# Flamingo block on eight cores: the first halves of two wv chunks issued by ScalarE, ctx's chunks whole by SyncE, small loads behind tanh, orders remade

## The chip, the cores and the metric

One Trainium2 chip, all eight cores, one element of the batch on each; nothing is exchanged between them. The metric is device microseconds of the slowest core. Engines: PE (TensorE: matmuls, transposes), DVE (VectorE), ACT (ScalarE), POOL (GpSimd), SP (SyncE, which only issues loads and stores). SP and ACT each have a DMA queue of their own; the page names them q1 (SP) and q10 (ACT).

## The reference

A gated cross-attention and a feed-forward with ternary weights, both added to x with a tanh gate. Per core x is 224 x 512, ctx 750 x 384; 16 heads of 64; hidden width 2048.

```
xn = layernorm(x)
q, k, v = xn @ Wq, ctx @ Wk, ctx @ Wv              # 512 -> 1024, 384 -> 1024, 384 -> 1024
x = x + tanh(g_xattn) * (softmax(q k^T / 8) v @ Wo + bo)
h = bitlinear(layernorm(x), w_fc) + gate * (xn2 @ v^T @ fast_b^T @ u^T)
x = x + tanh(g_ffn) * bitlinear(relu(h)^2, w_proj)
bitlinear(x, w): scale = mean |w| per row; x @ (clip(round(w / scale), -1, 1) * scale)^T
```

## The kernel before

Every engine has a list of steps written out by hand in the table ORDER, and runs it from first to last. A step is a kind with numbers (V.4.1, K.2.0, rows.3). In the list of the tensor engine `@n` is the PSUM bank that the step takes. Waits come from the code of each kind, not from the list: a step waits on semaphores of the steps and loads that it reads, and a step that takes a bank waits until the bank's last holder has been read out.

The steps that matter here:

- Loads by SP, in the order of its list: ctx.0 to ctx.2 (ctx transposed, three chunks of 128 rows and 750 columns, 375 KB each); wv.d.half (chunk d of wv, columns 0 to 511 or 512 to 1023, 256 KB each); x; wk.0 to wk.2 and wq.0 to wq.3 (512 KB each); bo (a broadcast to 128 partitions, 256 KB); rows.0 to rows.7 (w_fc, then w_proj, 1 MB each). ctx.0 is loaded in two pieces: its first 250 columns under the chunk's semaphore, the other 500 as the step `rest` under s_rest. Further down the list stand u, the copies of Q and K, the transposes T.0 to T.7 of the ternary weights, wo and the stores.
- ACT, before its list begins, issues five loads: the scalars g_xattn, g_ffn and gate, each broadcast to 128 partitions (4 bytes each), and then v_low and fast_b_t. Its first step, tanh.0, waits for the three scalars.
- PE first runs AWAKE = 30 matmuls of 128 x 128 that compute nothing of use, after the identity is ready. Then the V steps: V.n.d multiplies 125 keys (c = n // 2) of chunk d of ctx with 512 columns (half = n % 2) of chunk d of wv, all in fp32; three d's make one V. Twelve n's times three d's are 36 steps. V.n.0 needs ctx.0 (from n = 4 on, the rest too) and wv.0.half.
- Between the V steps stand the transposes X.0 to X.3 of the normalised x, and G.ctx_wk and G.wq, which spread the maxima of ctx and wk, or of wq, over the partitions. G.ctx_wk waits for DVE's amax.wk; the cuts of ctx and wk into fp16 halves (steps cut, on ACT and DVE) wait for its result.
- Then come Q and K (projections per pair of heads), M (scores for the row maximum), R, S (scores), A (attention times values), from P.0.0 on the output projection, and F and Y, the two layers of the feed-forward.
- DVE: bo.0 multiplies the broadcast bo by tanh(g_xattn); POOL's residual.0 adds it to x. copies.0 reads fast_b; FB.0 on PE reads v_low and what copies.0 made. sum.i on ACT reads rows.i; rowscale.i, tern.i, round.i and trim.i make the ternary weights of it.

## Time and profile before

| | us |
|---|---|
| median of three runs | 207.48 (206.81 to 208.66) |
| profiled execution, its own time | 207.34 |
| its span, on core 4, the slowest | 205.6 |
| spans of the eight cores | 201.8 to 205.6 |

The busy shares on the slowest core are PE 95%, DVE 66%, ACT 57% and POOL 36%. A row of a timeline gives start, duration, engine, line, operation, out<-in and a count; in square brackets the idle time before it and what ended it. A matmul's duration runs over its successor's start, so the pace is start to start. "To landing" is from the issue to the semaphore.

### The profile page before, as it was taken

The page shows a single profiled execution, that of the slowest core. Times are in us where ns is not written, and L with a number is a line of the kernel's source. Part 1 is how long each engine was busy: PE and PEld are TensorE (multiplying, and loading weights), DVE is VectorE, ACT ScalarE, POOL GpSimd, SP SyncE. Part 2 cuts the span into 40 slices and gives each one's busy share as a digit, 9 for nine tenths or more (in the row PEclk, how much of TensorE's full clock was granted, in tenths as well). Part 3 has the DMA queues.
Part 4 walks back from the last instruction along what each step waited for, and adds up shares of the span by engine and source line. Part 5 has one row for each costly group of instructions (what it writes and reads, how often), then busy time and mean ns, then how long its engine had stood idle before and what let it go on. Part 6 is the DMA issues. An engine that isn't in the chain of part 4 may idle for free.

```text
span 205.6 us, 3754 instructions; the slowest of 8 cores (201.8 to 205.6 us)
## 1 busy us (share of the span) xinstructions
PE 195.3 (95%) x1298; PEld 145.0 (71%) x1298; DVE 136.3 (66%) x274; ACT 117.8 (57%) x268; POOL 74.7 (36%) x81
## 2 busy tenths in 40 slices
...
DMA packets 29107, 24.67 MB, mean 120 GB/s; under 512 B 20064, under 2 KB 23104, under 8 KB 28576
## 3 DMA queue, kind: packets, MB, share of 16 engines
...
q10 hardware_dynamic: 496, 0.04, 0.2%
...
HBM read 17.77 MB, written 0.46 MB: 89 GB/s over the span
## 4 chain that ended last, share of the span: by engine, by line
PE 83%; DVE 8%; DMA 3%; issue 3%; POOL 2%; SPq 0%; DVEq 0%
PE ps L1094 17%; PE ps L1016 16%; PE ps L1035 7%; PE ps L1180 7%; PE ps L1116 7%; PE ps L971 6%; PE ps L1050 5%; PE ps L1076 5%; PE ps L1077 4%; DMA proj_t<-in_wv 3%; PE ps L1025 2%; DVE keys_a L843 2%; POOL rows L445 2%; PE ps L1056 2%; DVE vals L472 1%
## 5 line engine op out<-in xcount | busy, mean ns | idle before, releaser
L1094 PE MATMUL ps<-e_room,vals 125*128 125x224 f32 x192 | 42.0, 355 | 0.0
L1016 PE MATMUL ps<-proj_t,e_room 128*125 128x512 f32 x72 | 35.2, 639 | 2.1 <-DMA proj_t<-in_wv 2.1
L853 DVE TENSOR_REDUCE row_max<-ps 112x1 bf16<-112x750 f32 x32 | 29.9, 933 | 10.4 <-PE ps L1050 9.7
L1094 PEld LDWEIGHTS ps<-e_room,vals 125*128 125x128 f32 x192 | 34.6, 190 | 1.7 <-issue 0.7
L707 ACT ACTIVATE e_room<-ps,score_scale 125x448 f32<-125x448 f32 x48 | 28.9, 630 | 10.2 <-issue 4.9
L445 POOL TENSOR_SCALAR rows<-rows,fc_inv 128x512 f32<-128x512 f32 (+1 forms) x20 | 20.9, 1064 | 36.0 <-DVE fc_inv L866 36.0
L1016 PEld LDWEIGHTS ps<-proj_t,e_room 128*125 128x125 f32 x72 | 14.1, 202 | 18.4 <-issue 18.3
L1035 PE MATMUL ps<-ctx_s,wk_s 128*128 128x375 f16 x144 | 25.0, 323 | 0.5 <-DVE keys_a L843 0.5
L613 POOL TENSOR_TENSOR early<-early,den 128x224 f32<-128x224 f32 x7 | 9.1, 1306 | 37.6 <-DVE den L857 37.6
L616 POOL TENSOR_TENSOR vals<-ctx_s,vals 128x224 f16<-128x224 f32 x16 | 9.7, 630 | 32.4 <-DVE vals L947 32.4
L1076 PE MATMUL ps<-q_a,keys_a 128*125 128x224 f16 x96 | 21.4, 263 | 0.0
L1077 PE MATMUL ps<-q_b,keys_b 96*125 96x224 f16 x96 | 21.1, 260 | 0.0
L1035 PEld LDWEIGHTS ps<-ctx_s,wk_s 128*128 128x128 f16 x144 | 13.9, 98 | 9.0 <-DVE keys_a L843 0.8
L857 DVE RECIPROCAL den<-den 128x224 f32<-128x224 f32 x8 | 12.4, 1547 | 10.1 <-ACT early L718 10.1
L843 DVE SCALAR_TENSOR_TENSOR keys_a<-ps,keys_a 64x375 f16<-64x375 f32 x32 | 17.5, 548 | 1.2 <-ACT keys_a L651 0.6
L600 POOL TENSOR_SCALAR tern<-rows 128x2048 f16<-128x2048 f32 x8 | 16.5, 2066 | 3.8 <-DMA fc_t<-tern 2.6
L651 ACT ACTIVATE keys_a<-ps 64x375 f16<-64x375 f32 x32 | 15.3, 479 | 4.2 <-PE ps L1035 2.7
L1050 PE MATMUL ps<-keys_a,q_a 128*112 128x375 f16 x64 | 15.8, 328 | 1.3 <-DVE row_max L853 0.7
L727 ACT ACTIVATE vals<-ps,relu_scale 128x112 f32<-128x112 f32 x32 | 9.3, 352 | 11.7 <-issue 6.5
L971 PE MATMUL ps<-ctx_s,fc_t 128*128 128x112 f16 x256 | 15.4, 213 | 0.0
L1180 PE MATMUL ps<-proj_t,vals 128*112 128x256 f16 (+1 forms) x96 | 15.4, 308 | 0.0
L971 PEld LDWEIGHTS ps<-ctx_s,fc_t 128*128 128x128 f16 x256 | 14.4, 98 | 1.0
...
## 6 DMA issues: line engine op xcount, KB each, us to landing
...
proj_t<-in_wv SPq DMA_DIRECT2D x6, 256.0 KB, 10.7
...
```

What stands on the lines that cost most here:

```text
L445: last = eng.tensor_scalar(part, part, inv, ROUND, ALU.mult, ALU.add)
L707: a.activation(e32[:, i % 2, b, :], ps[0:KT, S_BANK + (SBANKS * i + b) % S_RING, 0:2 * NQ], ACT.Exp, scale=score_scale[0:KT, :]).then_inc( ...
L843: last = v.scalar_tensor_tensor(out=keys_a[DH:P, slot, hh, cols], in0=ps[hh * DH:(hh + 1) * DH, bank_of[step], 0:KH], scalar=2.0 ** KV_EXP ...
L853: v.tensor_reduce(row_max[:, i % 2, t:t + 1], ps[0:SUB, M_BANK:M_BANK + 2, 0:KH], AX.XY, ALU.max).then_inc(done, 1)
L971: mm(hidden(n, k), fc_t[:, j, d, :], xT[:, half, d, tile(n // UNITS)], start=(half == 0 and d == 0), stop=False)
L1016: last = mm(ps[0:KT, bank_of["V", i, 0], :], ctx32[:, d * NK + c * KT:d * NK + (c + 1) * KT], wv32[:, d * INNER + half * D:d * INNER + (ha ...
L1035: last = mm(bank[:, 0:KH], wk_s[:, wh, d, i * P:(i + 1) * P], ctx_s[:, xh, d, step[2] * KH:(step[2] + 1) * KH], start=(k == 0), stop=(k == ...
L1050: last = mm(ps[0:SUB, M_BANK + half, 0:KH], q_a[:, i, t * SUB:(t + 1) * SUB], keys_a[:, slot, i % 2, half * KH:(half + 1) * KH], start=Tru ...
L1076: mm(dst, keys_a[:, slot, i % 2, keys], q_a[:, i, :], start=True, stop=False)
L1077: last = mm(dst, keys_b[:, slot, i % 2, keys], q_b[:, i, :], start=False, stop=True)
L1094: last = mm(ps[:, A_BANK, 0:NQ], vals[0:KT, c * PAIRS * 3 * DH + cols.start: c * PAIRS * 3 * DH + cols.stop], e32[:, i % 2, b, k * NQ:(k + ...
L1180: last = mm(ps[0:SUB, place, cols], r_s[:, j, half, tile(s)], proj_t[:, j, cols], start=(j == 0 and half == 0), stop=(j == HCH - 1 and hal ...
```

## The change

- ACT, before its list, issues the first halves of wv's chunks 0 and 1 (steps wv.0.0 and wv.1.0 leave SP's list) and then the three scalars. v_low and fast_b_t are issued by ACT right behind the tanh.
- ctx.0 is one load of 375 KB; the step `rest`, its semaphore and the waits on it are gone.
- The orders of all engines are written anew with the same steps. SP's: bo.0 goes from behind wq to between wv.1.1 and wv.2.1, and rows.0 from before wq.0 to behind wq.3. DVE's: bo.0 goes from behind K.0.0 to before amax.wk. POOL's: residual.0 right behind norm.0. PE's: banks and order of V, X and Q differ; V.3.2, V.1.1 and V.1.2 come among the Q and K steps; Q.5 and Q.1 are the first Q steps; later stages are permuted too.

```diff
--- before.py
+++ after.py
@@ -52,7 +52,6 @@
-FIRST_COLS = 2 * KT
@@ -114,64 +113,64 @@
     "sync": """
-        ctx.0 wv.0.0 rest.0 ctx.1 wv.1.0 ctx.2 wv.2.0 x.0 wk.0 wk.1 wk.2 wv.0.1 wv.1.1 wv.2.1 rows.0 wq.0 wq.1
-        wq.2 wq.3 bo.0 rows.1 rows.2 u.0 Q.1 Q.0 K.0.0 rows.3 K.2.1 K.2.0 T.0 K.1.0 K.0.1 rows.4 T.1 Q.5 Q.6 Q.3
...
+        ctx.0 ctx.1 ctx.2 wv.2.0 x.0 wk.0 wk.1 wk.2 wv.0.1 wv.1.1 bo.0 wv.2.1 wq.0 wq.1
+        wq.2 wq.3 rows.0 rows.1 rows.2 u.0 K.1.1 Q.0 rows.3 Q.4 K.0.0 K.0.1 Q.5 K.1.0 rows.4 Q.3 T.0 Q.7 Q.1
...
     "gpsimd": """
-        norm.0 tern.0 tern.1 trim.0 trim.1 residual.0 tern.2 tern.3 tern.4 umake.0 trim.2 mul.0 trim.3 trim.4
...
+        norm.0 residual.0 tern.0 tern.1 trim.0 trim.1 tern.2 tern.3 umake.0 trim.2 tern.4 mul.0 trim.3 tern.5
...
     "scalar": """
-        tanh.0 peak.ctx.2 V.0 V.10 V.6 peak.wk.1 V.2 V.4 X.0 X.3 X.2 cut.ctx.0 cut.ctx.2 cut.ctx.1 cut.wk.2
-        cut.wk.0 cut.wk.1 peak.wq.1 peak.wq.3 X.1 sum.0 V.8 sum.1 Q.1 Q.0 K.0.0 sum.2 K.2.1 K.0.1 Q.2 K.2.0 Q.4
...
+        tanh.0 peak.ctx.2 V.4 V.8 V.10 peak.wk.1 V.6 V.0 V.2 X.0 X.2 cut.wk.2 cut.wk.1 cut.ctx.1 cut.ctx.2
+        cut.wk.0 peak.wq.1 cut.ctx.0 X.1 peak.wq.3 X.3 sum.0 sum.1 K.1.1 Q.0 sum.2 K.0.1 Q.1 Q.4 Q.5 K.0.0 K.1.0
...
     "vector": """
-        peak.ctx.0 peak.ctx.1 amax.ctx norm.0 peak.wk.0 peak.wk.2 copies.0 amax.wk G.ctx_wk cut.ctx.0 cut.ctx.2
-        peak.wq.0 cut.wk.2 cut.wk.0 peak.wq.2 cut.wk.1 amax.wq V.5 cut.ctx.1 V.11 V.7 rowscale.0 V.3 G.wq V.9
-        score.0 rowscale.1 round.0 Q.0 Q.1 round.1 K.0.0 bo.0 K.2.1 K.0.1 Q.2 K.2.0 Q.4 M.0.0 K.1.0 M.0.1 V.1
...
+        peak.ctx.0 peak.ctx.1 amax.ctx norm.0 peak.wk.0 peak.wk.2 bo.0 amax.wk copies.0 G.ctx_wk peak.wq.0
+        cut.wk.2 cut.wk.1 cut.ctx.1 V.9 peak.wq.2 V.11 cut.ctx.2 cut.ctx.0 amax.wq cut.wk.0 V.7 V.5 rowscale.0
+        G.wq score.0 rowscale.1 round.0 Q.0 K.1.1 round.1 rowscale.2 V.3 K.0.1 Q.1 Q.4 K.0.0 K.1.0 K.2.0 M.0.0
...
     "tensor": """
-        V.2.0@0 V.6.0@1 V.10.0@2 V.4.0@3 V.8.0@4 V.0.0@5 V.0.1 V.10.1 V.4.1 V.0.2 V.10.2 V.6.1 V.6.2 V.2.1 V.2.2
-        V.4.2 V.8.1 V.5.0@0 V.7.0@1 X.0@2 V.11.0@3 X.3@2 X.2@5 G.ctx_wk@6 V.9.0@2 V.11.1 V.11.2 V.1.0@5 V.7.1
-        V.3.0@6 V.5.1 V.8.2 V.5.2 V.9.1 V.9.2 X.1@7 V.3.1 V.3.2 G.wq@7 V.7.2 Q.0@0 Q.1@3 K.2.0@1 K.0.0@4 K.0.1@2
-        K.2.1@6 K.1.1@0 Q.2@3 Q.4@4 K.1.0@6 M.0.0 Q.6@7 V.1.1 M.0.1 V.1.2 Q.5@1 M.1.0 R.0@4 Q.3@5 M.1.1 S.0.0
...
+        V.4.0@0 V.6.0@1 V.0.0@2 V.10.0@3 V.8.0@4 V.2.0@5 V.8.1 V.0.1 V.6.1 V.4.1 V.4.2 V.8.2 V.10.1 V.10.2 V.6.2
+        V.0.2 V.2.1 V.2.2 V.5.0@0 V.1.0@1 X.0@2 V.9.0@3 G.ctx_wk@2 X.2@4 V.11.0@5 V.11.1 V.5.1 V.9.1 V.9.2
+        V.3.0@2 X.1@4 V.5.2 X.3@6 V.11.2 V.3.1 V.7.0@3 V.7.1 V.7.2 Q.5@4 Q.1@5 G.wq@0 K.1.1@3 Q.0@6 K.0.1@0
+        K.2.0@7 Q.4@6 V.3.2 K.0.0@3 K.1.0@2 Q.3@0 Q.7@5 M.0.0 V.1.1 V.1.2 M.0.1 Q.6@6 FB.0@0 R.0@1 M.1.0 K.2.1@5
...
@@ -507,11 +505,6 @@
-                elif kind == "ctx" and i == 0:
-
-                    sp.dma_start(ctx32[:, 0:FIRST_COLS], ctx_t[0:P, 0:FIRST_COLS]).then_inc(s_in[kind][0], 16)
-                elif kind == "rest":
-                    sp.dma_start(ctx32[:, FIRST_COLS:NK], ctx_t[0:P, FIRST_COLS:NK]).then_inc(s_rest, 16)
@@ -618,10 +611,11 @@
             a = nc.scalar
+
+            for d in range(2):
+                act.dma_start(wv32[:, d * INNER:d * INNER + D], wv[d * P:(d + 1) * P, 0:D]).then_inc(s_in["wv"][2 * d], 16)
             for n, gg in enumerate((g_xattn, g_ffn, gate)):
                 act.dma_start(scal[:, n:n + 1], gg.to_broadcast([P, 1])).then_inc(s_small, 16)
-            act.dma_start(v32, v_low).then_inc(s_lowrank, 16)
-            act.dma_start(fbt[:], fast_b_t).then_inc(s_lowrank, 16)
@@ -629,6 +623,8 @@
                     a.activation(tanh_g[:], scal[:, 0:2], ACT.Tanh).then_inc(done, 1)
+                    act.dma_start(v32, v_low).then_inc(s_lowrank, 16)
+                    act.dma_start(fbt[:], fast_b_t).then_inc(s_lowrank, 16)
...
@@ -1010,8 +1002,6 @@
                     pe.wait_ge(s_in["ctx"][d], 16)
-                    if d == 0 and c * KT >= FIRST_COLS:
-                        pe.wait_ge(s_rest, 16)
```

## Rows read from the trace of the kernel before

**Rows 1.** The page, part 1: busy us (share of the span) and instructions, core 4.
```profile
PE 195.3 (95%) x1298; PEld 145.0 (71%) x1298; DVE 136.3 (66%) x274; ACT 117.8 (57%) x268; POOL 74.7 (36%) x81
```

**Rows 2.** PE's waits on core 4: us in total, times, longest us.
```profile
PE ps L1016 <- DMA proj_t<-in_wv: 2.1, 1, 2.1
```

**Rows 3.** Stretches of core 4: length; busy us (count) of PE, PEld, DVE, ACT, POOL.
```profile
41.90:61.60 19.70, 17.94 (x98) 12.81 (x97) 18.01 (x39) 17.12 (x45) 12.55 (x12) 1.00 0.45 99
61.60:108.00 46.40, 46.40 (x310) 38.35 (x310) 42.66 (x86) 34.28 (x66) 29.79 (x31) 1.00 0.75 197
```

**Rows 4.** Timeline of core 4's first microseconds: start, us, engine, line.
```profile
0.80 0.39 ACTq L622 DMA_DIRECT2D scal<-in_g_xattn  x1
...
1.28 0.42 SPq L508 DMA_DIRECT2D proj_t<-in_wv  x1
...
2.43 3.38 PE L964 MATMUL ps<-ident 128*128 128x128 f16 x30 [2.43 <-DVE ident_b L740]
...
11.75 0.83 ACT L671 ACTIVATE ctx_s<-e_room 128x750 f16<-128x750 f32 x1 [3.25 <-DMA e_room<-in_ctx_t]
```

**Rows 5.** First V records: timelines of cores 4, 2, 0, 1; records counted, core 4.
```profile
7.94 19.50 PE L1016 MATMUL ps<-proj_t,e_room 128*125 128x512 f32 x38 [2.13 <-DMA proj_t<-in_wv]
...
7.23 16.71 PE L1016 MATMUL ps<-proj_t,e_room 128*125 128x512 f32 x38 [1.42 <-DMA proj_t<-in_wv]
...
7.33 18.59 PE L1016 MATMUL ps<-proj_t,e_room 128*125 128x512 f32 x38 [1.52 <-DMA proj_t<-in_wv]
...
7.99 1.09 PE L1016 MATMUL ps<-proj_t,e_room 128*125 128x512 f32 x2 [2.18 <-DMA proj_t<-in_wv]
...
7.90:13.90 6.00, 5.96 (x7) 2.43 (x8) 1.00 1.03 329
13.90:19.90 6.00, 6.00 (x15) 2.63 (x14) 1.00 1.00 293
```

**Rows 6.** Loads of core 4 by time of issue: KB, us to landing.
```profile
e_room<-in_ctx_t SPq DMA_DIRECT2D x1, 125.0 KB, 3.5
scal<-in_g_xattn ACTq DMA_DIRECT2D x1, 0.5 KB, 3.4
...
proj_t<-in_wv SPq DMA_DIRECT2D x1, 256.0 KB, 6.5
```

**Rows 7.** Stretches of core 4; the last two figures are DMA share and GB/s.
```profile
2.00:3.50 1.50, 1.07 (x11) 1.07 (x12) 0.36 (x2) 0.05 (x1) 1.06 (x1) 1.00 0.30 80
3.50:5.50 2.00, 2.00 (x21) 2.00 (x20) 0.00 (x0) 1.23 (x1) 2.00 (x1) 1.00 0.16 31
5.50:7.00 1.50, 0.31 (x3) 0.04 (x1) 0.00 (x0) 0.00 (x0) 1.44 (x2) 1.00 0.82 174
7.00:8.00 1.00, 0.06 (x1) 0.09 (x1) 0.00 (x0) 0.00 (x0) 1.00 (x1) 1.00 0.98 331
```

**Rows 8.** Core 4: bo and wv.0.1, KB and us to landing; bo's issue; sum.0.
```profile
proj_t<-in_bo SPq DMA_DIRECT2D x1, 256.0 KB, 16.8
...
proj_t<-in_wv SPq DMA_DIRECT2D x1, 256.0 KB, 13.1
...
17.13 2.20 SPq L505 DMA_DIRECT2D proj_t<-in_bo  x1
...
39.33 0.62 ACT L683 ACTIVATE waste<-rows 128x512 f16<-128x512 f32 x1
```

**Rows 9.** Chain that ended last, core 4: bo.0, halves of K, Q on DVE; Q, K on PE.
```profile
54.08 1.09 DVE proj_t L811
...
55.20 0.54 DVE keys_a L843
...
57.94 0.46 DVE q_b L834
...
62.96 1.51 PE ps L1025 x8
...
76.58 1.44 PE ps L1035 x9
```

More of the change, by code:

```diff
@@ L139 @@
+        relu.15 relu.13 square.13 relu.14 square.14 square.15
     """,
     "vector": """
[L141 to L144 removed]
```

78 lines of the change are left out of this document (36 added, 42 removed).

## The prediction

> **What bounds the kernel now.** I read the page's busy line first: TensorE (PE) is busy 195.3 of 205.6 us, VectorE 66%, ScalarE 57% [rows 1]. So the question is where PE's other 10.3 us lie. The first timeline and the view of PE's waits give 2.43 us before its first instruction [rows 4] and 2.1 us for the first wv chunk, its longest wait once it runs [rows 2]. By stretches, PE is idle for 1.76 us between 41.9 and 61.6 and for nothing between 61.6 and 108 [rows 3]. From the first V matmul on, PE's own work in order is nearly all of the time; other engines count only if they make PE wait.
>
> Two things at the front are not PE's work. The 30 wake-up matmuls run from 2.43 to 5.81, then PE sits until 7.94, when wv's first half chunk has landed (issued 1.28, 6.5 us to landing) [rows 4, 6]. And the first V matmuls run slowly: core 4 starts only 7 records between 7.9 and 13.9, and 15 in the next 6 us [rows 5]. In those first 6 us a record takes about 0.85 us, later 0.43: the lower of the two levels of TensorE's clock, 1.2 against 2.4 GHz, although the clock column prints 1.00 there. (A V step is two records, 72 records for 36 steps.)
>
> How much this decides is seen by comparing cores. From each core's span take the start of the first V matmul and the length of its first 38 records: core 4, 205.6 - 7.94 - 19.50 = 178.2; core 2, 201.8 - 7.23 - 16.71 = 177.9; core 0, 203.8 - 7.33 - 18.59 = 177.9 [rows 5]. All that follows costs 178 us on each of these three, and the slowest core is the one that starts late and stays slow longest.
>
> **What the change does there.** Beside SyncE's loads run today ScalarE's three broadcasts, and the first of either land together: g_xattn 3.4 us after its issue, the first piece of ctx.0 3.5. wv.0.0, the second load on its queue, needs 6.5 [rows 6]. Between 3.5 and 5.5 us the DMA engines are busy for a sixth of the time and move 31 GB/s, though two large loads are issued and waiting; the full rate, 331 GB/s, comes only from 7 us on [rows 7]. After the change the first pair is wv.0.0 (issued at about 0.8 by ScalarE) with ctx.0 whole, the second wv.1.0 with ctx.1, and the broadcasts come behind.
>
> When does the first pair land? Lower bound: as today's first pair, 3.5 us after 0.81, so 4.3. The two hold 375 + 256 = 631 KB where that pair held 125.5; at 331 GB/s 631 KB take 1.95 us, and from the first movement at 2.0 that ends at about 4.0, so both routes fit 4.3 to 5. Upper bound: the rate is set by bytes and ramps as it does now. Today's stretches move 1.5 us x 80 + 2.0 x 31 + 1.5 x 174 = 443 KB by 7.0, and 331 more by 8.0; 631 KB, 646 thousand bytes, are reached at 7.6. Today's first pair and wv.0.0, 390 thousand bytes, are reached at 6.7 and land at 7.8; with the same 1.1 the landing is 8.7. I take 5, since the empty stretch of 3.5 to 5.5 speaks against a limit by bytes. PE is then free at 5.81 and V starts at about 5.85: minus 2.09 us.
>
> The Trainium skill, DMA: Bandwidth & Descriptors, "Issuing engines are not separate DMA queues", speaks against this: loads of all issuers share the same 16 engines, and a second issuer saves only the time of issuing. By that sentence wv.0.0 would gain the 0.48 us between the issue at 1.28 and 0.80; it is a rival below. The trace bears it out in so far as one load's speed hangs on what stands beside it.
>
> **The clock.** With no gap the wake-up matmuls lead straight into V. At the higher level 38 records take 16.3 us (38 x 0.43). What the lower level costs today is what they take beyond that: 3.2 us on core 4, 2.3 on core 0, 0.4 on core 2, after PE had stood idle for 2.13, 1.52 and 1.42 us [rows 5]. Core 1's first pair of records took 1.09 us, where two slow ones need over 1.7; there the wake-up had raised the clock before V began [rows 5]. So the wake-up is not for nothing, and the idle time behind it is what separates it from V. Without that time I expect at the slowest core neither core 4's 3.2 nor core 2's 0.4: I take 1.1, nearer to core 2, an estimate between these rows and no more. The 38 records then take 17.4 instead of 19.50: minus 2.1 us. Bounds: nothing (19.5), and 16.3 (minus 3.2).
>
> **The small moves.** ctx.0 in one piece: SyncE saves three issues of 0.4 us or more [rows 4]; later loads move up by up to the two microseconds that are now empty. I count nothing for it. Its cost, 250 KB more ahead of the first matmul, is in the landing above; the second semaphore wait vanishes. v_low and fast_b go behind tanh: two issues, of about 0.4 us each as g_xattn's was, more if the queue is full. Behind them on ScalarE is peak.ctx.2, before which the engine idles 3.25 us today [rows 4]. Price 0; without that cover 0.8, and still not on PE's path until amax.wk.
>
> rows.0 goes behind all of wq. It then has ahead of it what bo.0 has today, which lands at 17.13 + 16.8 = 33.9 [rows 8]. Its reader sum.0 starts at 39.33 today [rows 8], about 35.4 after a shift of 3.9, so 1.5 us are left even if no load speeds up; wq arrives earlier. Price 0.
>
> bo.0 goes ahead: VectorE now does its 1.09 us before amax.wk [rows 8, 9], and PE's G.ctx_wk waits for that with all of PE behind it. PE reaches it after 21 V steps: 5.85 + 17.4 + 2 x 0.86 + 0.2 for X.0 = 25.2. bo.0 is issued at about 9.5; with its neighbours' 13.1 us it lands at 22.6, amax.wk is done at 23.9, 1.3 us of cover. With the 16.8 that bo.0 needs now it lands at 26.3 and PE stalls 2.4 us [rows 8, 9].
>
> The remade orders. Between 41.9 and 61.6 VectorE is busy 18.0 of 19.7 us and PE waits for it [rows 3]; an earlier V helps only if VectorE's chain moves too. That chain hangs on G.ctx_wk's result, hence on PE, and moves with it, by some 3.7 us. From there to M.0.0 the new order holds the same peaks, cuts, five V copies and two rounds, loses bo.0 (1.09) and one Q (0.9), and gains one K (1.1) and a rowscale of two tiny instructions, for which I put 0.4: 0.5 us shorter [rows 9]. Meanwhile PE has ahead of M.0.1, at which it waited at 61.6, one Q more (1.51), one K less (1.44) [rows 9] and V.1.2 (two records, 0.86): 0.9 us more to fill its wait. So the stage keeps pace; at best its 1.76 us of idle time vanish. For all later stages I take no change: PE is full there, the multiset of its steps is the same, and VectorE has 8% free between 61.6 and 108 [rows 3]. Bounds for all of it: -1.8 and +2.4.
>
> **Sum.** The profiled execution took 207.34 us, span 205.6 plus 1.74 around it. 205.6 - 2.09 - 2.1 = 201.4, plus 1.74 = 203.2. The median of the runs is 207.48, 0.14 above the profiled one, so I leave it at 203.2.
>
> **Rivals.**
> A, as above, 203.2, own range 201.3 to 204.8: 0.58.
> B, V pays for the lower clock what it pays now: only 2.09 is won, 205.2. For it: core 0, idle for 1.52 us only, still paid 2.3. Against: core 2, idle for 1.42, paid 0.4. 0.13.
> C, bo.0 lands late and PE stalls at G.ctx_wk up to 2.4 us, or as much is lost at another place of the remade orders: 205.6 at most. Against: the loads start earlier. 0.13.
> D, the change does not do what it says: only the issue is saved, 0.48 us, and V starts at 7.46 with the slow stretch as now: 206.9. 0.05.
> E, the other side: the first movement is limited by bytes, ctx.0 whole lands at 8.7, V starts 0.8 later: 208.1. It decides from a landing later than 7.94 on. For it: core 4 moved 174 GB/s from 5.5 to 7.0 with the engines 82% busy [rows 7]. 0.05.
> F, VectorE's or ScalarE's chain in the heads falls behind PE, since the stage of 41.9 to 61.6 has only 1.7 us of slack: each microsecond costs one; beyond 4.2 us slower than now, beyond 6.3 slower by over 1%. Nothing in the counts above shows it. 0.06.
>
> Range 201.3 to 206.2: it takes in A, B, C, and -1.8 for the orders, and leaves out D, E and F, 0.16. A measurement here can tell about 1%, that is 205.4 and 209.6. Faster by over 1%: A, 0.08 of B, 0.09 of C, 0.75; slower: 0.04, of F; within 1%: 0.21.
>
> **What would show it.** Right: the first V record at 5.8 to 6.0, with wv.0.0 and ctx.0 landed before; the first 38 records in 16.3 to 17.8 us; span less start less those still about 178 on each core; the spread between cores under 2 us. Wrong: a PE wait for ctx or wv beyond 5.85 (D, E); 19 us or more for the 38 records (B); a PE wait before G.ctx_wk's matmul (C); over 2 us of PE idle before the first scores or among the heads (F).

## The result, and the profile after

| | before | after |
|---|---|---|
| median of the comparable runs, us | 207.5 | 205.3 |
| ratio after / before | | 0.9897 (95%: 0.9867 to 0.9927) |
| mean span of the cores in the profiled run, us | 204.2 | 202.0 |

The change wins 1.03%, 2.1 us; 4.2 were forecast. Executions in which the cores of one die, or of both, ran at a granted clock of 0.86 throughout took about 20 us longer (22 of 87 of the kernel before, 5 of 16 of the kernel after in this comparison, all 39 of small_late, small_late2, awake60, best_a, both, both_split and late_split); they, and one run of the kernel after at 207.61, are in no ratio, and such cores are in no table or reading of spans.

First the spans. In the profiled run of the kernel after, six cores can be compared (us, and mean granted clock):

```profile
core 0: 200.6 us, clock 0.998
core 1: 203.0 us, clock 0.999
core 2: 202.9 us, clock 1.000
core 3: 201.6 us, clock 0.998
...
core 6: 200.8 us, clock 1.000
core 7: 203.2 us, clock 1.000
```

Next the wake-up and the first V records, from the timelines of cores 0, 1, 2, 3, 6 and 7 in this order (start, us, count; in brackets the idle time before). They answer to [rows 4] and [rows 5]:

```profile
5.95 17.43 PE L1006 MATMUL ps<-proj_t,e_room 128*125 128x512 f32 x40 [0.41 <-DMA e_room<-in_ctx_t]
...
6.63 19.86 PE L1006 MATMUL ps<-proj_t,e_room 128*125 128x512 f32 x40 [0.82 <-DMA e_room<-in_ctx_t]
...
2.43 3.38 PE L956 MATMUL ps<-ident 128*128 128x128 f16 x30 [2.43 <-DVE ident_b L734]
7.93 17.43 PE L1006 MATMUL ps<-proj_t,e_room 128*125 128x512 f32 x40 [2.12 <-DMA e_room<-in_ctx_t]
...
5.88 17.50 PE L1006 MATMUL ps<-proj_t,e_room 128*125 128x512 f32 x40
...
5.61 17.71 PE L1006 MATMUL ps<-proj_t,e_room 128*125 128x512 f32 x40
...
6.95 17.43 PE L1006 MATMUL ps<-proj_t,e_room 128*125 128x512 f32 x40 [1.36 <-DMA e_room<-in_ctx_t]
```

The group now has 40 records, not 38, so 17.43 is all at the fast pace (40 x 0.43 = 17.2). V starts at 5.6 on one core and at 7.9 on another, and where it waits in this run it waits for ctx.0, no longer for wv. In some of the variants below that issue the same two loads first (issue_only, bo_behind, after_late) it is wv.0.0 that comes last; either of the pair can be the late one.

To see where the 2.1 us come from, each core's span is cut as in the prediction: start of V, the time from there to the end of the 38th record, and the remainder. Means over the comparable cores, with the smallest and the largest:

| | span | start of V | 38 records | remainder | cores |
|---|---|---|---|---|---|
| before | 204.15 | 7.73 (7.2 to 8.2) | 18.28 (16.5 to 19.3) | 178.1 (177.8 to 178.4) | 8 |
| after | 202.02 | 6.49 (5.6 to 7.9) | 16.87 (16.4 to 18.8) | 178.6 (177.5 to 179.8) | 6 |
| difference | -2.13 | -1.24 | -1.41 | +0.5 | |

(Records counted by their starts plus 0.43 for the last: this is why core 4 before has 19.34 here and 19.50 in [rows 5].) The three columns answer to the three terms of the sum: -2.09, -2.1 and 0. The time is that of the slowest core, and of the six the three slowest are nearly level, each for a cause of its own: core 2 (202.9) starts at 7.93, core 1 (203.0) needs 18.84 for its 38 records, and core 7 (203.2) starts at 6.95 and has the largest remainder, 179.8.

The loads do run earlier. Core 3, stretches (length, busy us of PE, PEld, DVE, ACT, POOL, clock, DMA share, GB/s), answers to [rows 7]; below it its loads by time of issue (KB, us to landing), which answer to [rows 6] and [rows 8]:

```profile
2.00:3.50 1.50, 1.07 (x11) 1.08 (x12) 0.36 (x2) 0.00 (x0) 1.07 (x1) 1.00 0.72 176
3.50:5.50 2.00, 2.00 (x22) 2.00 (x20) 0.00 (x0) 1.28 (x1) 2.00 (x1) 1.00 1.00 303
```

```profile
proj_t<-in_wv ACTq DMA_DIRECT2D x2, 256.0 KB, 5.8
proj_t<-in_bo SPq DMA_DIRECT2D x1, 256.0 KB, 15.6
scal<-in_gate ACTq DMA_DIRECT2D x1, 0.5 KB, 9.7
```

The nearly empty stretch is gone: 303 GB/s from 3.5 to 5.5 where it was 31. The six cores move 237 (core 7) to 303 there. Core 2, which starts last, has

```profile
2.00:3.50 1.50, 1.07 (x11) 1.07 (x12) 0.36 (x2) 0.00 (x0) 1.06 (x1) 1.00 0.61 134
3.50:5.50 2.00, 2.00 (x21) 2.00 (x20) 0.00 (x0) 1.28 (x1) 2.00 (x1) 1.00 1.06 257
```

That is 1.5 x 134 + 2.0 x 257 = 715 thousand bytes by 5.5 us, more than the 646 thousand of ctx.0 and the first half of wv's chunk 0. Yet V waits for ctx.0 until 7.93, when the trace's packets add up to 1265 thousand: loads issued behind the pair were moved beside it. On the six cores the first 646 thousand bytes had been moved by 4.0 to 5.4 us.

Last, what costs the remainder its 0.5 us. PE's waits on core 7 (us in total, times, longest), answering to [rows 2]:

```profile
PE ps L1006 <- DMA e_room<-in_ctx_t: 1.4, 1, 1.4
PE ps L338 <- DVE amax L758: 1.3, 1, 1.3
PE ps L1025 <- DVE vals L470: 0.9, 1, 0.9
PE ps L1040 <- DVE keys_a L835: 0.9, 1, 0.9
PE ps L1040 <- DMA q_a<-q_a: 0.4, 1, 0.4
```

The wait for amax is G.ctx_wk's: 1.3 us on cores 3 and 7, 0.3 and 0.2 on cores 2 and 6, none on 0 and 1. The wait for q_a is a score step that needs Q.2's copy: 0.7 on core 1, 0.4 on core 7. Neither is in the kernel before. VectorE's timeline on core 3 shows what stands ahead of G.ctx_wk:

```profile
25.04 0.49 DVE L803 TENSOR_SCALAR proj_t<-proj_t,tanh_g 128x512 f32<-128x512 f32 x1 [3.59 <-DMA proj_t<-in_bo]
25.44 0.15 DVE L758 TENSOR_REDUCE amax<-peaks 128x1 f32<-128x3 f32 x1
25.50 2.86 DVE L812 COPY fbt_rep<-fbt 16x16 f32<-16x16 f32 x8
28.28 0.41 DVE L786 TENSOR_REDUCE amax_all<-ps 128x2 f32<-128x256 f32 x1
```

and PE's and POOL's at the same time:

```profile
25.73 0.68 PE L338 MATMUL ps<-ident,amax 128*128 128x128 f32 x4 [1.29 <-DVE amax L758]
```

```profile
25.61 2.50 POOL L602 TENSOR_TENSOR xt<-xt,proj_t 112x512 f32<-112x512 f32 x2 [4.87 <-DVE proj_t L803]
```

bo was issued at 9.34 and landed at 24.9; VectorE stood for 3.59 us ahead of amax.wk, whose own work is 0.15. PE lost 1.29. The next line adds a delay: copies.0, eight copies of 16 x 16, took 2.86 us, beside residual.0 on POOL, which bo.0 had released. In the kernel before the same eight took 0.69 (core 4, ahead of its bo.0):

```profile
21.98 0.69 DVE L820 COPY fbt_rep<-fbt 16x16 f32<-16x16 f32 x8
```

So VectorE read PE's G.ctx_wk at 28.28, and the cuts and all behind them on VectorE began that late.

### The profile page after: what moved, and what is told of

Same layout as the page of the kernel before. It is cut to its first block, busy times and chain, and to the rows that moved or that the text cites. A ratio compares the mean times of both kernels' runs of the same rounds, so it can differ in the third digit from the quotient of the medians.

```text
span 224.1 us, 3748 instructions; the slowest of 8 cores (200.6 to 224.1 us)
## 1 busy us (share of the span) xinstructions
PE 218.4 (97%) x1298; PEld 161.3 (72%) x1298; DVE 136.7 (61%) x274; ACT 116.9 (52%) x268; POOL 70.8 (32%) x81
## 4 chain that ended last, share of the span: by engine, by line
PE 97%; DVE 1%; POOL 0%; issue 0%; POOLq 0%
PE ps L1084 20%; PE ps L1006 17%; PE ps L1025 12%; PE ps L1015 7%; PE ps L1170 6%; PE ps L1106 6%; PE ps L1040 6%; PE ps L963 6%; PE ps L1066 5%; PE ps L1067 5%; PE ps L1046 2%; PE ps L956 2%; PE ps L338 1%; PE ps L1153 1%; PE ps L998 1%; PE ps L1127 1%
## 5 line engine op out<-in xcount | busy, mean ns | idle before, releaser
L1084 PE MATMUL ps<-e_room,vals 125*128 125x224 f32 x192 | 49.8, 403 | 0.0
L845 DVE TENSOR_REDUCE row_max<-ps 112x1 bf16<-112x750 f32 x32 | 29.9, 935 | 25.7 <-PE ps L1040 25.5
L1084 PEld LDWEIGHTS ps<-e_room,vals 125*128 125x128 f32 x192 | 39.9, 219 | 2.1
L1006 PE MATMUL ps<-proj_t,e_room 128*125 128x512 f32 x72 | 39.0, 697 | 0.0
L1025 PE MATMUL ps<-ctx_s,wk_s 128*128 128x375 f16 x144 | 30.3, 367 | 0.0
L1006 PEld LDWEIGHTS ps<-proj_t,e_room 128*125 128x125 f32 x72 | 15.3, 220 | 17.6 <-issue 17.5
L1067 PE MATMUL ps<-q_b,keys_b 96*125 96x224 f16 x96 | 23.8, 287 | 0.0
L606 POOL TENSOR_TENSOR early<-early,den 128x224 f32<-128x224 f32 x7 | 6.3, 902 | 46.6 <-DVE den L849 46.6
L1067 PEld LDWEIGHTS ps<-q_b,keys_b 96*125 96x125 f16 x96 | 14.9, 156 | 2.1 <-issue 0.6
L711 ACT ACTIVATE den<-ps 64x224 f32<-64x224 f32 x16 | 5.6, 352 | 20.3 <-PE ps L1084 20.3
L1066 PEld LDWEIGHTS ps<-q_a,keys_a 128*125 128x125 f16 x96 | 14.9, 155 | 1.5 <-issue 0.3
L1015 PE MATMUL ps<-early,stage 128*128 128x224 f32 x64 | 15.7, 403 | 0.0
## 6 DMA issues: line engine op xcount, KB each, us to landing
stage<-in_wq SPq DMA_DIRECT2D x4, 512.0 KB, 16.6
```

The source lines that it names most:

```text
L845: v.tensor_reduce(row_max[:, i % 2, t:t + 1], ps[0:SUB, M_BANK:M_BANK + 2, 0:KH], AX.XY, ALU.max).then_inc(done, 1)
L1006: last = mm(ps[0:KT, bank_of["V", i, 0], :], ctx32[:, d * NK + c * KT:d * NK + (c + 1) * KT], wv32[:, d * INNER + half * D:d * INNER + (ha ...
L1015: last = mm(bank[:, 0:NQ], stage[:, d * INNER + i * P:d * INNER + (i + 1) * P], xT32[:, d, :], start=(d == 0), stop=(d == DCH - 1))
L1025: last = mm(bank[:, 0:KH], wk_s[:, wh, d, i * P:(i + 1) * P], ctx_s[:, xh, d, step[2] * KH:(step[2] + 1) * KH], start=(k == 0), stop=(k == ...
L1066: mm(dst, keys_a[:, slot, i % 2, keys], q_a[:, i, :], start=True, stop=False)
L1067: last = mm(dst, keys_b[:, slot, i % 2, keys], q_b[:, i, :], start=False, stop=True)
```

## The experiments

Theory throughout: the terms missed for causes of their own. The start is set by the bytes ahead of the first matmul, the clock's price by whether V follows the wake-up at once, and the new orders gain 1.6 us in the remainder and lose it at named places. Rivals: one of these explains all, or what is taken away comes back elsewhere. All tables cut the span as above.

**The kernel after once more** (after_again).

> The changed kernel as it is, for a profile beside these on one chip: V's start 5.6 to 7.9 us by core, up to 1.3 us of wait for amax and up to 1.8 for q_a, 205.4 us.

One comparable run, 204.98, where the kernel before had 207.8, 207.8 and 208.8: a gain of the same size.

**The two halves of the change.** issue_only: the kernel before with the new issuing (v_low and fast_b behind tanh too), its orders kept.

```diff
-        ctx.0 wv.0.0 rest.0 ctx.1 wv.1.0 ctx.2 ...
+        ctx.0 ctx.1 ctx.2 ...
+            for d in range(2):
+                act.dma_start(wv32[:, d * INNER:d * INNER + D], ...)
```

> The kernel before with the new way of issuing (ScalarE issues the first halves of wv 0 and 1, ctx.0 whole, small loads behind tanh) and the old orders. Theory 1 (the gain is in the issuing, the orders gave some of it back): V starts at 5.6 to 7.9 us by core, the first 38 records take 16.3 to 18.7 us on most cores, no wait before G.ctx_wk; 204 to 205 us, that is better than the changed kernel's 205.4. Theory 2 (orders and issuing belong together: with the old orders the loads that come earlier are not used): 206 to 207 us.

orders_only: the kernel before with the new orders, its issuing and its two pieces of ctx.0 kept.

```diff
-        V.2.0@0 V.6.0@1 V.10.0@2 V.4.0@3 V.8.0@4 V.0.0@5 ...
+        V.4.0@0 V.6.0@1 V.0.0@2 V.10.0@3 V.8.0@4 V.2.0@5 ...
```

> The kernel before with the new orders and the old way of issuing (ctx.0 in two pieces, wv by SyncE, scalars and small loads first). Theory 1: V starts at 7.2 to 8.2 as before; bo.0 ahead of amax.wk stalls PE before G.ctx_wk by up to 1.3 us or not at all, since PE comes later; 207.5 to 208.5 us. Theory 2: 207.5 us or less.

| | ratio (95%) | start | 38 records | remainder |
|---|---|---|---|---|
| issue_only | 0.9949 (0.9909 to 0.9989) | 6.96 | 17.45 | 178.0 |
| orders_only | 1.0034 (1.0005 to 1.0062) | 8.96 | 18.26 | 177.3 (176.2 to 179.6) |
| the kernel after | 0.9897 (0.9867 to 0.9927) | 6.49 | 16.87 | 178.6 |

The issuing wins at the front and leaves the remainder alone: 178.0 against 178.1. Its ratio, 0.9949, is half of the whole change's gain, so Theory 1's 204 to 205 us missed and Theory 2's 206 to 207 held. The orders by themselves lose. Their first step is V.4.0, which needs ctx.0's second piece, third in SyncE's list; PE's wait on core 5 of orders_only:

```profile
PE ps L1016 <- DMA e_room<-in_ctx_t: 5.0, 1, 5.0
```

With ctx.0 whole the first step needs no more than its load, so the two halves belong together. orders_only also shows what the new orders can do once V runs: a remainder of 176.2 to 176.4 on four of eight cores. The dearest has 179.6, and there PE waited 1.8 us for q_a.

**bo.0 ahead of amax.wk** (rival C). bo_behind is the kernel after with

```diff
-        ... peak.wk.2 bo.0 amax.wk copies.0 G.ctx_wk peak.wq.0
+        ... peak.wk.2 amax.wk copies.0 bo.0 G.ctx_wk peak.wq.0
```

> The changed kernel with one step of VectorE's list moved: bo.0 behind amax.wk and copies.0. If bo's late landing is what holds amax.wk (the wait of PE before G.ctx_wk of 0.2 to 1.3 us on five of six undisturbed cores), that wait goes to 0 and the time falls by 0.3 to 1.3 us below the changed kernel, to about 204.5. If amax.wk is late for wk's landing or for ScalarE's peak, the wait stays and the time is the same, 205.4.

Ratio to before 0.9882 (0.9829 to 0.9936); start 6.69, 38 records 17.54, remainder 177.6. No core waits for amax any more. On core 3:

```profile
21.88 0.16 DVE L758 TENSOR_REDUCE amax<-peaks 128x1 f32<-128x3 f32 x1
22.01 0.70 DVE L812 COPY fbt_rep<-fbt 16x16 f32<-16x16 f32 x8
22.63 0.48 DVE L803 TENSOR_SCALAR proj_t<-proj_t,tanh_g 128x512 f32<-128x512 f32 x1
24.86 0.42 DVE L786 TENSOR_REDUCE amax_all<-ps 128x2 f32<-128x256 f32 x1 [1.76 <-PE ps L338]
```

The copies are back at 0.70, and VectorE waits for PE at G.ctx_wk, not PE for VectorE. Core 3's remainder falls from 179.2 to 176.3. The total does not show the repair: the interval of its ratio holds the kernel after's 0.9897. Cores 4 and 5 of the same run waited 1.0 us each for q_a, so that wait is independent of this one. Core 4 has a remainder of 181.1, 4.8 more than core 3; PE stood idle for 3.0 us more in it, of which the wait for q_a explains 1.0. The rest stays open. (The expectation says that the kernel after waited for amax on five of six cores; its trace has four.)

The edit took away two things, bo ahead of amax.wk and the copies beside residual.0. copies_first is meant to take away the second alone:

```diff
-        ... peak.wk.2 bo.0 amax.wk copies.0 G.ctx_wk peak.wq.0
+        ... peak.wk.2 copies.0 bo.0 amax.wk G.ctx_wk peak.wq.0
```

> The changed kernel with one step of VectorE's list moved: copies.0 (eight copies of 16 x 16) ahead of bo.0 instead of behind amax.wk. bo.0 still stands ahead of amax.wk. In the changed kernel these copies take 2.7 us from the first to the last start on every core, in the kernel before and with bo.0 behind them 0.54; they then run beside GpSimd's residual.0 (2.5 us), which bo.0 releases, and VectorE's part of G.ctx_wk starts behind them. Theory (they are held up by residual.0, and VectorE's chain of the cuts, hence PE's later waits, by them): copies 0.54; VectorE's G.ctx_wk starts 1.0 us or less behind PE's, so 2.6 us after the end of the 38th V record where amax.wk is in time, and amax.wk's start plus about 1.1 where it is late, against amax.wk plus 2.85 in the changed kernel; remainder 176.2 to 177.5 on cores without a wait for q_a, against 177.5 to 179.8; ratio to the kernel before 0.983 to 0.988. Rival (bo's late landing alone makes the chain late, the copies only fill that time): remainder still 178 to 179.5 on the cores that start V early, ratio 0.988 to 0.992. Further rival (the copies are slow of themselves in this place, or wait for fast_b, which is now issued behind tanh): 2.7 us there too.

Ratio 0.988 (0.982 to 0.994), from two comparable runs, so the total does not tell the theory from the rival. The trace settles what slowed the copies: on its four comparable cores they take 0.69, on core 3 for one

```profile
21.78 0.69 DVE L812 COPY fbt_rep<-fbt 16x16 f32<-16x16 f32 x8
23.24 0.49 DVE L803 TENSOR_SCALAR proj_t<-proj_t,tanh_g 128x512 f32<-128x512 f32 x1 [0.77 <-DMA proj_t<-in_bo]
```

and the remainders are 176.5 to 177.8 (the last on core 1, where a tiny step of G.ctx_wk took 1.21 us instead of 0.17, again beside residual.0). Over the kernels the remainder mostly follows the start of VectorE's part of G.ctx_wk, counted from the end of the 38th V record:

| | G.ctx_wk on VectorE | copies, first to last start | remainder |
|---|---|---|---|
| before, 8 cores | 2.1 | 0.54 | 177.8 to 178.4 |
| bo_behind, cores 0, 1, 2, 3, 6 | 2.6 | 0.54 | 176.3 to 177.6 |
| copies_first, cores 2 and 3 | 2.6 | 0.54 | 176.5, 176.9 |
| q2_first (below), cores 3 and 4 | 2.6 | 2.71 | 176.1, 176.2 |
| q2_first, core 0 | 3.4 | 2.71 | 176.7 |
| after, core 1 | 3.3 | 2.71 | 177.5, with 0.7 for q_a |
| after, core 0 | 4.6 | 2.70 | 178.2 |
| after, cores 2 and 6 | 5.0, 4.9 | 2.70 | 178.6, 178.5 |
| after, core 3 | 5.9 | 2.70 | 179.2 |
| after, core 7 | 6.0 | 2.70 | 179.8, with 0.4 for q_a |

Slow copies alone cost nothing, as the two cores of q2_first show, on which bo.0 started a microsecond before the 38th record ended. What bo's lateness and what the copies cost is told apart by cores on which bo.0 starts equally late. Where it starts 1.1 to 1.8 us behind the end of the 38th record, the remainder is 178.2 to 178.6 with the copies beside residual.0 (six cores of the kernel after and split_ctx) and 177.1, 177.1 and 177.8 without (both and copies_first). Where it starts at most 0.6 behind, the remainder is 176.1 to 177.3 either way, on cores that do not wait for q_a. So the rival has a share too: the copies cost about 1 us, and only where bo is late, and bo's lateness costs the rest.

On cores whose 38 records end early (22.4, 22.4 and 23.4 on cores 0, 3 and 7) VectorE is late against them: a core that wins at the front loses here. One that is late anyway, core 1 at 25.5, loses little. So the loss falls on the cores that had gained.

**Q.2's copy behind wo.** In the new list SyncE issues Q.2's copy right behind wo.0; in the old one Q.7's stands there. Issue and landing, core 7 of split_ctx (its edit comes below), where PE waited longest for it:

```profile
69.28 0.53 SPq L545 DMA_DIRECT2D stage<-in_wo  x1
69.86 0.67 SPq L548 DMA_DIRECT2D q_a<-q_a  x1
```

```profile
stage<-in_wo SPq DMA_DIRECT2D x1, 2048.0 KB, 13.4
...
q_a<-q_a SPq DMA_DIRECT2D x1, 56.0 KB, 13.0
```

```profile
82.85 0.53 PE L1052 MATMUL ps<-keys_a,q_a 128*112 128x375 f16 x2 [1.45 <-DMA q_a<-q_a]
```

56 KB need 13.0 us, as long as the 2 MB that went in 0.6 us ahead. On the comparable cores of the kernels with this order the copy takes 9.4 to 13.1, and PE waits on some of those where it takes 11.8 or more. q2_first swaps the two:

```diff
-        K.2.0 Q.6 T.1 K.2.1 wo.0 Q.2 K.3.1 ...
+        K.2.0 Q.6 T.1 K.2.1 Q.2 wo.0 K.3.1 ...
```

> The changed kernel with SyncE's copy Q.2 ahead of wo.0 in its list (today it is behind, lands 13 us after its issue beside 2 MB of wo, and PE waits for it 0.4 to 1.8 us on some cores before M.4.0). If that wait sits on the slowest cores: the wait for q_a goes to 0 on all cores, wo lands about 0.7 us later without harm, time 0.4 to 1 us below the changed kernel, 204.5 to 205. If other waits take its place: waits gone, time the same, 205.4.

Core 0, the same two loads:

```profile
stage<-in_wo SPq DMA_DIRECT2D x1, 2048.0 KB, 10.2
...
q_a<-q_a SPq DMA_DIRECT2D x1, 56.0 KB, 1.8
```

On core 0 of the kernel after they took 10.3 and 10.0. The copy now lands after 1.8 to 2.2 us on all cores, wo no later than it did, and none of the six comparable cores waits for q_a. Ratio 0.9863 (0.9773 to 0.9952), from three comparable runs of 204.6 to 205.9; start 6.56, 38 records 17.72, remainder 176.5 (176.1 to 177.3) on six cores: 1.6 us under the kernel before and close to the -1.8 that the prediction kept as a bound. The interval holds the kernel after's ratio too. Not all of it is the swap's. In this run bo also landed sooner (14.4 us on core 0, against 15.9 on core 0 of the kernel after), VectorE's G.ctx_wk was at 2.6 to 3.6 on all six cores, and no core waited for amax. The swap is worth the 0.4 to 1.8 us of q_a on the cores that waited, one to three in a run.

**Both repairs** (both: the two edits above together).

> The changed kernel with both repairs to its orders at once: SyncE's list with Q.2 ahead of wo.0, VectorE's with bo.0 behind amax.wk and copies.0. Theory (the change's own orders contain two waits, and without them the stages behind V cost about 193 us less the start, where the changed kernel has 195 and the kernel before 194.4): no PE wait for amax and none for q_a on any core; span less start less the excess of the first V matmuls at 192.5 to 193.5 on most cores; ratio to the kernel before 0.980 to 0.987. Rival (a wait taken away is given back at the next late thing, so only the slowest core's start counts): rest near 194.5 to 195, ratio 0.988 to 0.992. Starts as in the changed kernel, 5.6 to 7.9, under both.

No ratio. Four comparable cores: start 6.43, 38 records 17.88, remainder 176.7 (176.1 to 177.1), span 200.98. No core waits for amax or q_a, and no new wait takes their place; it is no lower than q2_first, in whose run bo came in time.

**What sets the start.** split_ctx is the kernel after with ctx.0 in two pieces again, and V.2.0 and V.0.0, which need the first piece only, ahead:

```diff
+        ctx.0 rest.0 ctx.1 ...
-        V.4.0@0 V.6.0@1 V.0.0@2 V.10.0@3 V.8.0@4 V.2.0@5 ...
+        V.2.0@5 V.0.0@2 V.4.0@0 V.6.0@1 V.10.0@3 V.8.0@4 ...
```

> The changed kernel with ctx.0 again in two pieces (250 and 500 columns) and V starting with V.2.0 and V.0.0. Theory 1 (V's start at 5.6 to 7.9 us waits for 375 KB of ctx.0 beside wv.0.0): V starts at 5.6 to 6.6 on all cores, the slowest core gains about 1 us, 204.5. Rival (wv.0.0 lands as late as ctx.0 does, 4.5 to 6.9 us after its issue against 5.0 to 7.1, so the piece alone does not help): starts as in the changed kernel but for 0.2 us, 205.3.

small_late (run twice, the second time as small_late2) is the kernel before, with ScalarE's five small loads (the three broadcasts, v_low and fast_b_t) issued only once wv.0.0 has landed:

```diff
             a = nc.scalar
+            act.wait_ge(s_in["wv"][0], 16)
             for n, gg in enumerate((g_xattn, g_ffn, gate)):
```

> The kernel before with one wait more: ScalarE issues its five small loads only when wv.0.0 has landed; all else as before. Prediction's theory (the broadcasts of 4 bytes hold up the loads beside them, hence the empty stretch from 3.5 to 5.5 us): ctx.0's first piece lands at 4.3 or sooner, wv.0.0 at about 5.5 instead of 7.2 to 8.2, the stretch moves over 100 GB/s, V starts at 5.8 to 6.2; 205.5 us. Rival (the start of the transfers is slow whatever is in the queues, for example by the first reads): the stretch stays under 60 GB/s, wv.0.0 lands at 7 to 8; 207.5 us.

> The kernel before with the late small loads once more, on another chip, for its total: V starts 2 us sooner and pays 0.1 to 2.5 us for the lower clock where it paid 0.2 to 3.0, the rest as before, 194.4: 205 to 205.8 us, that is as fast as the changed kernel without new orders and without ScalarE's loads of wv. If the issuing by ScalarE has a merit of its own: 206 or more.

after_late puts the same wait into the kernel after, ahead of its three scalars.

> The changed kernel with one wait more: ScalarE issues the three scalars only when wv.0.0 has landed. In the kernel before the same wait brought wv.0.0's landing from 7.2-8.2 us down to 4.4-5.7 and V's start to 5.4-5.9 on all eight cores. Theory (the broadcasts still hold up ctx.0 and wv.0.0 though they stand third in ScalarE's queue): V starts by 5.9 on all cores, no wait for a load before it, 204 to 204.8 us. Rival (631 KB together are what takes until 5.6 to 7.9): starts spread as in the changed kernel, 205.4.

| | loads ahead of V's first step | scalars | start of V | cores |
|---|---|---|---|---|
| before | 381 KB | beside them | 7.2 to 8.2 | 8 |
| small_late, small_late2 | 381 KB | behind them | 5.4 to 5.9 | 16 |
| after | 631 KB | behind on ACT's queue | 5.6 to 7.9 | 6 |
| split_ctx | 381 KB | behind on ACT's queue | 5.5 to 6.8 | 8 |
| after_late | 631 KB | behind wv.0.0's landing | 5.6 to 8.5 | 8 |

The first two rows show that the small loads had emptied the queues. Without the small loads beside them the same loads, issued by the same engine at the same times, are in before the wake-up ends. (In these first 8 us the clock column of small_late reads 1.00.) Its core 4, stretches, then its first two loads, against 80 and 31 GB/s in [rows 7] and 3.5 and 6.5 us in [rows 6]:

```profile
2.00:3.50 1.50, 1.06 (x11) 1.07 (x12) 0.36 (x2) 0.00 (x0) 1.06 (x1) 1.00 0.83 229
3.50:5.50 2.00, 2.00 (x21) 2.00 (x20) 0.00 (x0) 0.00 (x0) 2.00 (x1) 1.00 1.00 181
```

```profile
e_room<-in_ctx_t SPq DMA_DIRECT2D x1, 125.0 KB, 2.5
...
proj_t<-in_wv SPq DMA_DIRECT2D x1, 256.0 KB, 3.5
```

small_late delays all five small loads, so by itself it does not say which of them matter. The packets of the trace do: on core 4 of the kernel before, ScalarE's queue moved 111 packets of 4 bytes from 3.5 to 5.5 us and nothing else, and its first packet of v_low came at 6.95. So what was in flight beside the large loads in the empty stretch was the broadcasts. But they empty it only in that place: in the kernel after, where they stand third to fifth on ScalarE's queue, they ran beside loads that moved 143 to 267 GB/s from 8 to 11 us. Why they hold up the first loads and not later ones is not shown.

The other rows show that the size of the first loads counts as well. With 631 KB ahead the start spreads up to 7.9 or 8.5, the scalars near or not; with 381 KB it ends at 6.8. It is not the rate at which these bytes could be moved, since the 646 thousand bytes had gone by 5.4 us at the latest; it is that the pair shares the engines with the loads behind it, and the larger pair is the longer in sharing. That last step is argued from the totals, not shown by an experiment.

after_late's one comparable run took 207.62, where the kernel before had 207.8, 207.8 and 208.8 and 204 to 204.8 were expected. It had a price: tanh moved to 17.6 on core 4, in front of peak.ctx.2, so that norm, X.0 and PE came late, and its remainder is 179.8:

```profile
17.57 0.20 ACT L626 ACTIVATE tanh_g<-scal 128x2 f32<-128x2 f32 x1 [9.09 <-DMA scal<-in_gate]
...
19.55 0.83 ACT L666 ACTIVATE ctx_s<-e_room 128x750 f16<-128x750 f32 x1 [1.78 <-issue]
```

```profile
PE ps L976 <- POOL early L108: 1.7, 1, 1.7
```

best_c is after_late with both repairs:

> The changed kernel with the late scalars, Q.2's copy ahead of wo.0, and bo.0 behind copies.0 on VectorE. If the three waits add up: no PE wait for ctx or wv, for amax or for q_a; span less start less what the lower clock costs V 192.5 to 193 us on all cores; 203 to 204 us. If others take their place (tanh is later now, so bo.0 too): above 204.5.

One comparable run, 208.24, where 203 to 204 were expected. Starts 5.9 to 7.0, remainder 180.5 on six cores, with the wait for POOL's norm up to 1.7 us: the repairs further down do nothing while the scalars' lateness stands in front of them. split_ctx itself measured 0.9925 (0.9886 to 0.9964), start 5.89, 38 records 17.0, remainder 179.0 (six of its cores waited 0.3 to 1.3 us for amax, and core 7 1.5 us for q_a): the earlier start was given back at bo, whose load did not come earlier with it, and at Q.2. The time expected for the earlier start, 204.5, did not come: the median of its seven comparable runs is 205.6.

**Both repairs, ctx.0 in two pieces** (both_split), and with the scalars behind wv.0.0 and tanh, copies.0 and bo.0 moved back (late_split):

```diff
-        tanh.0 peak.ctx.2 V.4 V.8 V.10 peak.wk.1 V.6 ...
+        peak.ctx.2 V.4 V.8 V.10 peak.wk.1 tanh.0 V.6 ...
-        ... amax.wk copies.0 bo.0 G.ctx_wk peak.wq.0 cut.wk.2 cut.wk.1
+        ... amax.wk G.ctx_wk peak.wq.0 cut.wk.2 cut.wk.1 copies.0 bo.0
```

> The kernel with both repairs, and ctx.0 again in two pieces with V.2.0 and V.0.0 first in PE's list. Theory (the start is set by how many bytes stand ahead of the first matmul): starts 5.5 to 6.8 against 5.6 to 7.9, rest 192.5 to 193.5, ratio 0.975 to 0.983. Rival (the start is won, but the gain in the mean start of 0.6 us is covered by the scatter of the clock term, 0.1 or 2.1 to 2.5 us from core to core, since the slowest of eight cores decides): ratio as with the two repairs alone, 0.980 to 0.987.

> As the one before, and ScalarE issues the three scalars only once wv.0.0 has landed; tanh stands behind V.10 in ScalarE's list, and copies.0 and bo.0 behind cut.wk.1 in VectorE's, so that nothing early waits for a scalar. Theory (the 4-byte broadcasts hold up the loads beside them, and where they come late the first loads land at 5.4 or earlier; their lateness cost the earlier kernel with late scalars 2 us only through tanh ahead of peak.ctx.2): starts 5.5 to 5.9 on all eight cores, no PE wait for POOL's norm, rest 192.5 to 194, ratio 0.970 to 0.980. Rival (tern and trim on GpSimd now wait behind residual.0 for bo.0, and the heads wait for them; or the lateness appears elsewhere): rest 195 or more, a PE wait of over 0.5 us for POOL or DVE, ratio 0.985 or more.

No ratio for either. both_split starts V at 5.5 to 5.9 on all eight cores, late_split at 5.4 to 5.6, so by the start each did what was expected. late_split's two comparable cores have spans of 201.1 and 199.7 and remainders of 177.9 and 176.9; core 6 loses 0.95 us inside its first steps. Whether a total of 203.2 or less can be had this way stays open.

**The clock.** awake60 is the kernel after with 60 wake-up matmuls instead of 30:

```diff
-AWAKE = 30
+AWAKE = 60
```

> The changed kernel with 60 wake-up matmuls instead of 30. It shows what the clock costs V: theory 1 (the lower clock at V's start is time that PE has not yet been busy): the last wake-ups run at half the time of the first, V starts at 7.5 to 9.2 us, and no core takes over 0.4 us more than 16.3 for its first 38 records. Rival (the clock falls or rises by chance of the core, whatever came before): some cores still pay 1.5 to 3 us. Time 206 to 207.5 either way, since V starts later.

PE on its core 1:

```profile
2.43 6.36 PE L956 MATMUL ps<-ident 128*128 128x128 f16 x60 [2.43 <-DVE ident_b L734]
```

No ratio. On its four comparable cores the 38 records take 16.36 (38 x 0.43 = 16.3): no V record is slow. But the wake-up ends later, at 7.1 to 8.6, and V starts there, mean 7.81. Start and 38 records together are 24.2, against 23.4 in the kernel after and 24.3 in q2_first: the clock's price is paid in wake-up time instead.

best_a has both repairs and 40 wake-ups begun at 1.2 us on a constant that is ready earlier:

> The changed kernel with three edits: Q.2's copy ahead of wo.0, bo.0 behind copies.0 on VectorE, and the wake-up (40 matmuls) reading the tile of ones, so that it begins at 1.2 us instead of 2.4. If the waits before G.ctx_wk and M.4.0 and the lower clock are what the change lacks: spans of 198 to 202, time 203.5 to 204. If V's start by ctx.0's landing (5.6 to 7.9) is most of it: 204.5 to 205.

No ratio. Four comparable cores: starts 6.1 to 8.1, 38 records 16.4 to 18.1, remainder 177.3, span 201.6. Its wake-up ended sooner, and two cores then stood still for over 2.5 us and took 17.9 and 18.1.

All comparable cores of fourteen kernels, 82 in number, sorted by the idle time of PE between wake-up and V:

| idle before V | cores | 38 records, us |
|---|---|---|
| under 0.4 | 29 | 16.4 to 17.8, all |
| 0.4 to 5.0 | 12 | 16.4 to 16.6 |
| 0.4 to 5.0 | 1 | 17.1 |
| 0.4 to 5.0 | 40 | 17.8 to 19.4 |

Without idle time no core pays over 1.5; with it three in four pay 1.5 to 3.1 and the others, but for one, nothing. In the mean that is 17.0 us without idle time (awake60 left out) and 17.9 with it, so the idle time costs 0.9 us in the mean. Why one core in four goes free stays open. How long the idle time is hardly matters: 2.12 us cost core 2 of the kernel after nothing, 0.82 cost core 1 2.5. Core 1 before shows the clock itself, in stretches:

```profile
6.00:9.30 3.30, 1.09 (x2) 0.29 (x2) 0.00 (x0) 0.20 (x1) 2.93 (x2) 1.00 0.91 292
9.40:12.70 3.30, 2.85 (x4) 1.32 (x5) 1.87 (x2) 0.00 (x0) 0.00 (x0) 0.50 1.04 315
12.80:16.00 3.20, 3.20 (x8) 1.35 (x8) 0.39 (x2) 0.89 (x2) 0.00 (x0) 1.00 1.03 290
```

After 2.18 us without work and two fast records it falls to 0.50, 1.2 GHz, for 3.3 us with four records in them, and then is back at 2.4 GHz, with eight in the next 3.2.

**All runs, by cores.** A profile shows one execution, and the start and the clock's price change from one to the next. The record has the spans of all cores in every run; here are the means over all cores with a granted clock above 0.97, beside those of the kernel before in the same comparison (number of cores in brackets):

| | mean span | before | difference |
|---|---|---|---|
| after_again | 201.1 (8) | 204.1 (64) | -3.0 |
| issue_only | 202.3 (90) | 203.9 (214) | -1.6 |
| orders_only | 204.5 (96) | 203.9 | +0.6 |
| bo_behind | 201.4 (44) | 203.9 | -2.5 |
| copies_first | 201.3 (42) | 204.0 (72) | -2.7 |
| q2_first | 201.4 (48) | 203.7 (80) | -2.3 |
| both | 201.4 (38) | 204.5 (80) | -3.1 |
| both_split, late_split | 201.0 (6), 201.0 (14) | 204.5 | -3.5, -3.4 |
| small_late, small_late2 | 201.9 (4), 201.3 (2) | 203.7, 204.1 | -1.9, -2.8 |

The kernel after itself has 201.8 over 144 cores of its 20 runs. Its repaired forms (bo_behind, copies_first, q2_first, both) have 201.3 to 201.4, so the repairs are worth 0.3 to 0.5 us in the mean span, less than the remainders of single profiles suggest. And the last row bears on the change as a whole: the kernel before with nothing but its small loads delayed, old orders and SyncE's loads of wv kept, gains about as much. These are six cores, so it is a hint, and its time as a whole stays open. both_split and late_split have the lowest means, on 20 cores.

## Why the prediction missed its size

The time, 205.3, lay in the range, in rival B's place by its number; the size of the change was half of what was forecast, and none of the three terms came out as put. The terms were worked out for core 4, then the slowest, and are compared here with the means. From the slowest core before, core 4, to the slowest of the six after, core 7, the start gives -0.99, the 38 records -2.93 and the remainder +1.47.

**The start, "V starts at about 5.85: minus 2.09 us": mis-sized, -1.24.** The mechanism was right: the wait for wv is gone and the empty stretch with it, and small_late and the packets show that the broadcasts had made it. What failed is "I take 5" for the landing of the first pair, ctx.0 whole and wv.0.0. As many bytes as the pair holds had indeed been moved by 4.0 to 5.4 us, at 237 to 303 GB/s from 3.5 to 5.5, but not all of them were the pair's: the loads issued behind it ran beside it, and ctx.0 landed 7.1 us after its issue at 0.81 on core 2, when twice the pair's bytes had gone. The working by bytes, "631 KB take 1.95 us", left out this sharing. The bounds of 4.3 and 8.7 held every core. The prediction also took one landing for all cores, where they differ by 2.3 us, and the late ones make the time. Rival D, only 0.48 us saved, falls: the mean start moved by 1.24. The Trainium skill's rule (DMA: Bandwidth & Descriptors, "Issuing engines are not separate DMA queues"), by which a second issuer saves only the time of issuing, is not contradicted by that: small_late, with all loads of wv issued by SyncE, starts V at 5.4 to 5.9. What counted was that the broadcasts went behind, not who issued.

**The clock, "The 38 records then take 17.4 instead of 19.50": the mechanism right, the term mis-sized, -1.41.** It assumed no gap, and the gap stayed on most cores because the start was late. With it a core pays nothing or about 2, as before; without it up to 1.5, for which "I take 1.1" was fair. In the mean the 38 records took 16.87, less than the 17.4 of the forecast, and three of the four cores with a gap paid nothing, which was luck: over all kernels three in four pay. What was mis-sized is the reference: core 4's 19.50, where the mean before was 18.28. What one core pays changes from run to run, so only the mean's gain could be had.

**bo.0, rival C at 0.13: it happened, on four of six cores, and further down.** The landing was bracketed, 22.6 to 26.3, and the lower end taken; core 3 had 24.9. The stall of PE is 0.2 to 1.3. The step that failed is "1.3 us of cover", by which the sum has no term for it; it was reckoned to PE's G.ctx_wk only. (bo.0 itself was cheaper than reckoned, 0.49 us and not 1.09.) Behind it VectorE itself was late, by bo and by the copies beside residual.0, which the working never priced: it did not ask what the moved bo.0 releases on GpSimd and what VectorE does beside that. The Trainium skill says of this (SBUF — State Buffer, "SBUF: two separate sides") that VectorE in a two-port mode and GpSimd share one pair of ports by an exclusive lock, so that the later one stands until the other is through. The trace agrees: residual.0 is two additions, from 25.61 and from 26.83; three copies start before 25.7, the next two only at 26.82 and 26.90, as the first addition ends (26.87), and the last three from 28.05 on, as the second ends (28.10).

**"So the stage keeps pace", all later stages 0: the sum is +0.5, of parts that were not seen.** The new orders are worth 1.6 us in the remainder (q2_first, both, two cores of bo_behind), near the lower bound of -1.8. In the kernel after they lose it at bo.0 and copies.0, by up to 3.4 us in VectorE's chain, and at a copy that the prediction never looked at, Q.2's behind wo.0. C was listed as an alternative to A, yet it adds to A, and that is a flaw in the list.

**"I count nothing" for the other small moves: no cost seen** for rows.0 and ctx.0's waits. tanh now waits for the gate until 12.97 on core 3, and peak.ctx.2 behind it comes at 13.83 instead of 11.75 in [rows 4]; PE is in V and does not wait.

The check named at the end, "span less start less those still about 178 on each core", helped most: 177.5 to 179.8 where it had been 177.8 to 178.4. A spread that wide says at once that there is a new wait behind V, and the cores that show it were the ones that had won at the front.
